# Attention times values with the two parts of V in one 512-column product

## The edit

V's high and low part of a key block stand side by side in SBUF, so that pTh meets both in one product of 512 columns: the first half of `op` collects high x high, the second half high x low. The product of pTl goes to the first half as before. `output` gets an operation more: it adds the scaled second half to x1t, then, behind a wait, the scaled first half to that.

```diff
-        v = buf("v", [P, 2, TB, D], FP32R)
+        v = buf("v", [P, TB, 2, D], FP32R)
...
                     for part in range(2):
-                        sp.dma_start(f32(v[:, part, n * 4:(n + 1) * 4, :]),
+                        sp.dma_start(f32(v[:, n * 4:(n + 1) * 4, part, :]),
                                      d.v[part, :, bass.ds(row, 4), :]).then_inc(v_loaded[n], 16)
...
                     ks = slice(k * P, (k + 1) * P)
-                    ins = three(op[:, 0:D], (pTh[:, c % 2, ks], pTl[:, c % 2, ks]), (v[:, 0, kc, :], v[:, 1, kc, :]),
-                                kc == 0, kc == TB - 1)
+                    pe.matmul(op[:, 0:2 * D], pTh[:, c % 2, ks], v[:, kc, :, :].rearrange("p a d -> p (a d)"),
+                              start=(kc == 0), stop=False)
+                    ins = pe.matmul(op[:, 0:D], pTl[:, c % 2, ks], v[:, kc, 0, :], start=False, stop=(kc == TB - 1))
                 ins.then_inc(o_done, 1)
...
                     dve.wait_ge(x2_stored, i * 16)
+                dve.wait_ge(dve_step, n)
+                n = step(dve.scalar_tensor_tensor(x1t[:], op[:, D:2 * D], rinv[:], x1t[:], ALU.mult, ALU.add))
                 dve.wait_ge(dve_step, n)
                 dve.scalar_tensor_tensor(x2t[:], op[:, 0:D], rinv[:], x1t[:], ALU.mult, ALU.add).then_inc(x2_set, 1)
```

## The computation

```python
qkv = x @ w_qkv.T + b_qkv
Q, K, V = jnp.split(qkv, 3, axis=-1)
Q, K = (_rope(Q), _rope(K))
...
index_scores = jnp.einsum('bhqk,bqh->bqk', head_scores, iw)
_, top_idx = jax.lax.top_k(index_scores, 64)
...                                   # attn_bias: 0 at top_idx, -inf elsewhere
logits = jnp.einsum('bqd,bkd->bqk', Q, K) * scale + attn_bias
attn = jax.nn.softmax(logits, axis=-1)
attn_out = jnp.einsum('bqk,bkd->bqd', attn, V)
return attn_out @ w_o.T + b_o         # the kernel folds w_o into V
```

## Baseline

| what | value |
|---|---|
| median of 3 runs | 2449.55 us (2449.44 to 2449.61) |
| profiled execution: time, span | 2448.6 us, 2446.8 us |
| TensorE (PE) busy | 2384.7 us, 97% |
| weight loads (PEld) busy | 2035.5 us, 83% |
| VectorE (DVE) busy | 2027.2 us, 83% |
| ScalarE (ACT) busy | 1717.4 us, 70% |
| GpSimd (POOL) busy | 1388.5 us, 57% |
| products into op: pTh with high V, pTl, pTh with low V | 295.5, 289.3, 289.1 us busy, 1024 each |
| loads of v | 32 of 512 KB, median 6.0 us to landing |

### Its profile

How to read it: one execution, slowest core, us unless ns; L and a number is a source line. 1 busy time by engine, 2 the same in 40 slices (tenths; PEclk the granted TensorE clock), 3 DMA queues, 4 the chain that set the end, 5 groups by cost and what they waited for, 6 DMA issues and landing times. The chain is left out here.

```text
span 2446.8 us, 51828 instructions
## 1 busy us (share of the span) xinstructions
PE 2384.7 (97%) x14252; PEld 2035.5 (83%) x14252; DVE 2027.2 (83%) x8899; ACT 1717.4 (70%) x2263; POOL 1388.5 (57%) x907
## 2 busy tenths in 40 slices
PE   7999999999689999999999999999999989999999
PEld 5888888888568888888888888888888878888888
DVE  6788788887688999999999999999999986676675
ACT  5465554655488998889899889889888964344342
POOL 3224324243388888888888888888888850000000
PEclk9999999999899999999999999999999999999999
DMA  4357465665941112521112511125211111121211
GB/s 128 83 170 195 139 193 158 172 177 167 258 163 49 47 52 60 155 94 52 52 51 79 169 48 52 52 66 170 69 52 52 52 31 59 52 69 60 69 60 43
DMA packets 222991, 239.52 MB, mean 98 GB/s; under 512 B 34784, under 2 KB 167904, under 8 KB 222944
## 3 DMA queue, kind: packets, MB, share of 16 engines
q1 hardware_dynamic: 220256, 236.87, 33.5%
q10 hardware_dynamic: 2688, 2.10, 0.4%
HBM read 142.30 MB, written 96.60 MB: 98 GB/s over the span
## 5 line engine op out<-in xcount | busy, mean ns | idle before, releaser
L1937 DVE MAX8 cand<-sc 128x8 f32<-128x32 f32 x4096 | 401.7, 184 | 0.1
L1893 POOL TENSOR_TENSOR u<-u,relus 128x1024 f32<-128x1024 f32 x126 | 303.3, 2407 | 18.1
L1890 POOL TENSOR_TENSOR u<-u,relus 128x1024 f32<-128x1024 f32 x126 | 302.9, 2404 | 18.1
L1887 POOL TENSOR_TENSOR u<-u,tie 128x1024 f32<-128x1024 f32 x126 | 303.1, 2406 | 10.5
L1767 ACT ACTIVATE relus<-relus,iw 128x1024 f32<-128x1024 f32 x252 | 290.6, 1153 | 12.0
L1593 PE MATMUL op<-v,pTh 128*128 128x256 f32 x1024 | 295.5, 289 | 2.2 <-DVE pTl L1921 2.1
L1594 PE MATMUL op<-v,pTl 128*128 128x256 f32 x1024 | 289.3, 282 | 0.0
L1595 PE MATMUL op<-v,pTh 128*128 128x256 f32 x1024 | 289.1, 282 | 0.0
L1758 ACT ACTIVATE relus<-tp_shared 128x1024 f32<-128x1024 f32 x256 | 260.0, 1016 | 15.5 <-PE tp_shared L1609 15.5
L1758 ACT ACTIVATE relus<-zp_odd 128x1024 f32<-128x1024 f32 x256 | 260.1, 1016 | 4.9 <-PE zp_odd L1609 2.7
L1921 DVE TENSOR_TENSOR pTl<-pt,pTh 128x512 fp32r<-128x512 f32 x251 | 173.1, 690 | 72.2 <-ACT pTh L1774 68.2
(11 more groups left out here) (271 smaller groups left out, 7291.2 us busy)
## 6 DMA issues: line engine op xcount, KB each, us to landing
iq<-iq_scratch SPq DMA_DIRECT2D x64, 256.0 KB, 3.8
iq_odd<-iq_scratch SPq DMA_DIRECT2D x64, 256.0 KB, 3.8
qT<-qT_scratch SPq DMA_DIRECT2D x64, 256.0 KB, 2.6
kT<-kT_scratch SPq DMA_DIRECT2D x64, 256.0 KB, 4.4
v<-v_scratch SPq DMA_DIRECT2D x32, 512.0 KB, 6.0
xaa<-in_x SPq DMA_DIRECT2D x16, 512.0 KB, 3.5
xra<-in_x SPq DMA_DIRECT2D x16, 512.0 KB, 6.5
csa<-in_cs_t SPq DMA_DIRECT2D x16, 512.0 KB, 6.5
```

The costliest lines, as they stand in the source:

```text
L1887: pool.tensor_tensor(u[:, keys], u[:, keys], tie[:], ALU.add).then_inc(pool_step, 1)
L1890: pool.tensor_tensor(u[:, keys], u[:, keys], relus[:, 2, keys], ALU.add).then_inc(pool_step, 1)
L1893: pool.tensor_tensor(u[:, keys], u[:, keys], relus[:, 1, keys], ALU.add).then_inc(u_set, 1)
L1937: n = step(dve.max(ranks[:, g, :], quads[:, g // (BLOCK // GRP), g % (BLOCK // GRP), :, :]))
```

## Forecast, written ahead of the run

The prediction took TensorE to set the pace in the attention stage: 1024 blocks x 11 ns = 11 us gained, less 1 us for imperfect fit, so 2449.5 - 10 = 2439.5 us, range 2434 to 2450.

## Timing with the edit

About level: a run takes 0.15% less time than it did.

| | before | after |
|---|---|---|
| median | 2450.49 us (20 runs, 2445.53 to 2453.41) | 2446.37 us (20 runs, 2443.95 to 2450.27) |
| ratio after to before | | 0.9985, 95% interval 0.9979 to 0.9991 |
| profiled span | 2446.8 us | 2446.1 us |

The change makes the kernel faster by 3.7 us (0.0015 x 2450; interval 2.2 to 5.1), where 10 were forecast.

A forecast was written before the change was run, and what follows sets the result against it.

The forecast's parts named there:

- the outcome within 0.2%: Whole kernel: the time after the change stays within 0.2% of the time before; chance 0.20.
- the forecast's sum: Whole kernel: 11 us gained on TensorE, less 1 us for imperfect fit, so 2449.5 - 10 = 2439.5 us.
- The stream's saving: Values' products on TensorE: 0.357 us per key block becomes 0.346, 11 ns less, over 1024 blocks 11 us.
- The pace of TensorE: Attention stage: TensorE, busy 200 of 200 us, sets the pace, so a nanosecond saved there should shorten the tile.
- The added pass: VectorE, per tile: a second 128x256 accumulator pass of 0.47 us should fit into 0.77 us idle before quarter 1's low part.
- The forecast's way to the slower side: VectorE's pass does not fit, tiles handed on 0.4 us later: 26 us against 11, 2464 us; slower by over 0.2% 0.10.
- the loads in 1 KB pieces: Loads of values into SBUF, 1 KB pieces instead of 4 KB: about a tile's time of slack, nothing counted.

## Looking back

### Why the prediction was too high

**The main cause.** The time fell by 3.7 us (2.2 to 5.1) instead of 10 for two reasons, each of about the same weight. The shorter products save TensorE 0.10 us a tile, 6.6 us in 64 tiles, where 11 were counted. And of these 0.10 us the tile keeps 0.042, because TensorE arrives sooner at work that other engines release at their own time: in every second tile the logits of the third quarter of the keys wait for VectorE's first mask, the pass that empties the PSUM bank they need, and take 0.075 us back. The time lies inside the range of 2434 to 2450 us, but in the outcome within 0.2% that had been given 0.20, beside 0.70 for a gain of more; no step of the forecast's sum led there.

**The stream's saving.** The prediction took 0.119 us for a product of 256 columns and 0.227 for one of 512, so 11 ns a block of 128 keys. The first held: 0.119 us, and 0.117 behind a merged product. That of 512 columns was read from one stretch of logits at the low end; over some 900 us the logits stood 0.230 us apart, and the merged product in its new place costs 0.233. A block went from 0.357 to 0.350 us, and over whole tiles the saving was 6.4 ns a block. This is the term that was mis-sized first, by about two fifths.

**The pace of TensorE.** That a nanosecond saved in TensorE's stream shortens the tile was the step that failed as such. TensorE was busy 200 of 200 us and the waits listed for it were small, but with the products of high weights and low values left out of the kernel before, 1.9 us a tile, the tile shrank by 0.29 us, from 20.91 to 20.62, and the kernel from 2450.75 to 2427.07 us in a single run instead of by 122 us. The values' products lie between the transposes of the second quarter and the logits of the third, and through the same stretch a chain runs over the other engines: ScalarE's high part, VectorE's low parts, scores and maxima, the mask, then the exponentials and the next transposes. It needs about as long as TensorE does: without those products TensorE waited in each tile, up to 0.7 us for the low part, 0.4 for the mask and 0.3 for ScalarE. The Trainium skill, "Perfetto Trace Analysis", Identifying the Most-Contended Engine, warns that matmul busy per cent is not a good measure of how close TensorE is to its roofline. No run here measures the roofline; what this case adds is that 200 us busy of 200 did not mean that a shorter stream shortens the tile, as 1.6 of 1.9 us a tile did not come back.

**What took the gain back.** In each tile a check product on TensorE sums up counts; ScalarE computes from it whether the selection of keys has to be done again, and VectorE reads that answer and branches before its first mask. From the check product to that mask it is 1.75 to 1.80 us, before and after the change. With eight maxima of VectorE moved out of the way, so that it sat idle for 0.89 us ahead of the mask, it was still 1.73 to 1.84 us. The fourth quarter of the values and a score unit stand in that time on TensorE; the shorter quarter ends sooner, but the mask does not come sooner. In the tiles that wait, the first product of the logits started 2.58 instead of 2.64 us behind the check product, but the second at 2.89 as against 2.90. With the first mask put ahead of the reading of the answer (which leaves out that a selection done again would reach the first 512 keys), the wait vanished, the tiles that had it took 20.874 instead of 20.972 us, and the kernel ran at 0.9971 of before (0.9959 to 0.9983). With that order on both sides the traces give the change 0.08 us a tile instead of 0.042. The launch times do not confirm this: they differ by 3.6 us with that order, 2441.32 us against a single run of 2444.89.

**The added pass.** Here the forecast held: it fits into the time in which VectorE waits for ScalarE ahead of the low part of the second quarter, which went from 0.77 to 0.24 us. With the pass left out, two tiles took 41.73 us, as with it, and the launch 2444.75 us beside 2446.37, with intervals that overlap. The forecast's way to the slower side, a pass that does not fit, did not come about. Nor do the loads in 1 KB pieces show in the waits: 7.1 us to landing instead of 6.0, with no wait of TensorE on them.

**What stays open.** In the other tiles the two score units ahead of the third quarter of the values take 0.026 us more after the change. No run isolates that. The 60 tiles of the steady pattern account for 2.6 of the 3.7 us; the rest lies within the interval.

### What to carry to other kernels

An engine that is busy all the time need not set the pace: here a wait of 0.08 us showed only as a longer product. Follow the chain through the other engines once around the loop and compare its length with the tile before counting a saving in full. Leaving a piece of work out of the kernel is the quick test of how much any faster form of it can bring; here 0.29 us came of 1.9. Merging these products kept the number of columns and saved 7 ns of 357 a block; a price that small is to be taken from many products, not from one stretch.

### What the runs showed of the hardware

At a granted clock of 1.00 (2.4 GHz) products of 256 and 512 columns cost 0.119 and 0.233 us in the stream. An estimate worked out from the two is 0.445 ns a column and 5 ns fixed; with the 0.230 us of the logits it is 0.434 ns and 8 ns. So one product of 512 columns is hardly cheaper than two of 256. The Trainium skill, "TensorE: Matmul & The Clock Gate", Back-to-back issue gap, gives an isolated gap of the columns over 2.4 plus 2.5 ns, so 109 and 216 ns; the trace agrees that the fixed part is small, and both products here are some 8 to 9% dearer than that.

Reading an answer into a register and branching on it is not free on VectorE. With eight maxima moved out of the way and VectorE idle, the first instruction behind the branch started at 1223.30 us, 1.16 us after ScalarE's answer had ended (1221.89 + 0.25). The runs do not part this time into the wait, the read and the branch.
